# Expert layers' attention: queries and keys stored apart, the mask written by TensorE, fetches issued by SyncE

### Which function is being tuned?

```python
def _attention(x, wq, wk, wv, wo):          # 16 heads of 8
    q, k, v = ...                            # projections, split in heads
    q = q * cos + _rotate_half(q) * sin
    k = k * cos + _rotate_half(k) * sin
    scores = jnp.einsum('bhqd,bhkd->bhqk', q, k) * HEAD_DIM ** (-0.5)
    causal = jnp.triu(jnp.ones((S, S), bool), k=1)
    scores = jnp.where(causal, -jnp.inf, scores)
    attn = jax.nn.softmax(scores, axis=-1)
    out = jnp.einsum('bhqk,bhkd->bhqd', attn, v)
    return out.transpose(0, 2, 1, 3).reshape(B, S, EMBED) @ wo
```

### Which lines change?

The stack and the scratch tensor have queries and keys as an outer dimension, so that each is fetched by its own pair of DMAs, and sequence 0's first two pairs of heads by DMAs of their own. SyncE issues all fetches, between its other DMAs; the queries of a sequence are written one sequence earlier. The last steps of GpSimd's splitting are reordered, queries first. In the first steps, VectorE fills the constants of the stack and the values and splits the first keys, whose writes ScalarE issues; TensorE projects sequence 1 before the first query scores. For the mask, a matmul of a constant with the identity writes it in the diagonal blocks before the scores are accumulated on it, and one `tensor_reduce` of VectorE takes the maxima of both heads of a pair. Not shown in the diff below are the places where only a semaphore's name or an index's order follows from this.

```diff
-    b["attn_future"] = np.concatenate([np.zeros((P, 384)), (j < q) * -1e30], axis=1)
+    b["attn_future_keys"] = (j > q) * -1e30
...
                     for i, c in BY_QUERIES[u]:
-                        n = (i + 1) * P
-                        for e in range(2):
-                            last = nc.vector.tensor_tensor_reduce(rows[:, e, c:c + n], rows[:, e, c:c + n], w("attn_future")[:, 512 - n:512], -1.0, 3e38,
-                                                                  ALU.add, ALU.min, biggest[:, i, 2 * p + e:2 * p + e + 1])
+                        last = nc.vector.tensor_reduce(biggest[:, i, 2 * p:2 * p + 2], rows[:, :, c:c + (i + 1) * P], AX, ALU.max, negate=True)
...
+                def clear():
+                    for n in range(2):
+                        nc.vector.memset(stack[:, n, 1, :, :].bitcast(F32), BOTH_ONES).then_inc(set_up, 1)
+                    nc.vector.memset(vals[:, :, :], 0.0).then_inc(vals_cleared, 1)
+                    dve.wait_ge(vals_cleared, 1)
+                    nc.vector.memset(vals[:, :, VW + D:VW + D + 1], 1.0).then_inc(set_up, 1)
...
+                clear()
                 turn_products(0, 0, 0, 2)
                 turn_products(0, 1, 0, 2)
+                split_first_keys()
                 outer.statistics(dve, 1)
+                turn_products(1, 0, 0, 2)
+                turn_products(1, 1, 0, 2)
                 for p in range(4):
...
-                turn_products(1, 0, 0, 2)
-                turn_products(1, 1, 0, 2)
...
-                            if at == (1, 2) and front(s + 1):
-                                load_stacks(s + 1)
...
+                def load_stack(s, n, first, last, landed):
+                    sp.wait_ge(written[n], (s + 1) * PART_DMAS * 16)
+                    if s < 2:
+                        sp.wait_ge(set_up, 3)
+                    else:
+                        sp.wait_ge(score_done, unit(s - 2, PAIRS - 1, UNITS - 1))
+                    for e in range(2):
+                        sp.dma_start(stack[64 * e:64 * e + ROWS, s % 2, n, first:last, :].rearrange("p n c -> p (n c)"),
+                                     scratch[s % 2, n, e].rearrange("j (d n) c -> (j d) n c", n=PAIRS)[:, first:last, :].rearrange("p n c -> p (n c)")).then_inc(landed, 16)
+
+                write_parts(0, 0)
                 for n in range(2):
-                    write_parts(0, n)
+                    load_stack(0, n, 0, FIRST_PAIRS, first_pairs)
+                for n in range(2):
+                    load_stack(0, n, FIRST_PAIRS, PAIRS, stack_ready[0])
+                write_parts(1, 0)
                 send_max(0, 0)
                 for s in range(SEQS):
                     send_max(s, 1)
                     if front(s + 1):
-                        for n in range(2):
-                            write_parts(s + 1, n)
+                        load_stack(s + 1, 0, 0, PAIRS, stack_ready[(s + 1) % 2])
+                        write_parts(s + 1, 1)
+                        load_stack(s + 1, 1, 0, PAIRS, stack_ready[(s + 1) % 2])
                     for m in range(2, QUADS):
                         send_max(s, m)
                     if s + 1 < SEQS:
                         send_max(s + 1, 0)
+                    if front(s + 2):
+                        write_parts(s + 2, 0)
...
                     for i, c in BY_QUERIES[u]:
                         for e in range(2):
+                            first = c == 0
+                            mm(rows[:, e, c + i * P:c + (i + 1) * P], future[:, :], ident[:, :], start=first, stop=first, skip_group_check=not first)
+                    for i, c in BY_QUERIES[u]:
+                        for e in range(2):
                             own = slice(64 * e, 64 * e + ROWS)
-                            last = mm(rows[:, e, c:c + (i + 1) * P], stack[own, b, p, 0, i * P:(i + 1) * P], stack[own, b, p, 1, 0:(i + 1) * P],
-                                      start=True, stop=True)
+                            last = mm(rows[:, e, c:c + (i + 1) * P], stack[own, b, 0, p, i * P:(i + 1) * P], stack[own, b, 1, p, 0:(i + 1) * P],
+                                      start=False, stop=True, skip_group_check=True)
...
                 turn_rows(0)
                 project(0, 0, 4)
+                turn_rows(1)
+                project(1, 0, 4)
                 for p in range(4):
                     for u in range(UNITS):
                         query_rows(0, p, u)
                     if p == 2:
                         turn_max(0, 0)
-                turn_rows(1)
-                project(1, 0, 4)
```

More of the change, by code:

```diff
@@ L1268, in attention_stage @@
     PLACE = {j: (u, c) for u, tiles in enumerate(BY_KEYS) for j, c in tiles}
-    STACK_DMAS, PART_DMAS = 2, 6
+    STACK_DMAS, PART_DMAS, FIRST_PAIRS = 4, 6, 2
     PLACES = ((0, 3), (3, 2), (5, 1))
@@ L1276, in attention_stage @@
         outer = InputNorm(nc, ctx, k, f"attn{n_stage}_outer", 1e-5, 1e-6)
-        ident = sb("ident", [P, P], BF16)
+        ident, future = sb("ident", [P, P], BF16), sb("future", [P, P], BF16)
         xr, xrT = sb("xr", [P, TILES, P]), sb("xrT", [P, 2, 512])
         qk, turned, parts = sb("qk", [P, 2, 512]), sb("turned", [P, 2, 512]), sb("parts", [P, 2, 3, 512], BF16)
-        stack = sb("stack", [P, 2, PAIRS, 2, 512], BF16)
+        stack = sb("stack", [P, 2, 2, PAIRS, 512], BF16)
         vals = sb("vals", [P, TILES * HEADS, 3 * VW])
@@ L1286, in attention_stage @@
         normed, normedT = sb("normed", [P, TILES, P]), sb("normedT", [P, 512])
-        scratch = nc.dram_tensor(f"attn{n_stage}_scratch", (2, 2, 6, 64, 2, 512), BF16, kind="Internal").ap()
-        set_up, pool_set_up, dve_step, rec_step = sem("set_up"), sem("pool_set_up"), sem("dve_step"), sem("rec_step")
+        scratch = nc.dram_tensor(f"attn{n_stage}_scratch", (2, 2, 2, 6, 64, 512), BF16, kind="Internal").ap()
+        set_up, vals_cleared, dve_step, rec_step = sem("set_up"), sem("pool_set_up"), sem("dve_step"), sem("rec_step")
         pool_step = [sem(f"pool_step{n}") for n in range(2)]
-        xr_ready, xrT_done, xrT_ready, qk_done, qk_read, part_ready = (
-            sem(n) for n in ("xr_ready", "xrT_done", "xrT_ready", "qk_done", "qk_read", "part_ready"))
+        xr_ready, xrT_done, xrT_ready, qk_done, qk_read, first_pairs = (
+            sem(n) for n in ("xr_ready", "xrT_done", "xrT_ready", "qk_done", "qk_read", "first_pairs"))
+        part_ready, first_split = [sem(f"part_ready{n}") for n in range(2)], sem("first_split")
         written, stack_ready = [sem(f"written{n}") for n in range(2)], [sem(f"stack_ready{n}") for n in range(2)]
@@ L1313, in _ @@
                 k.await_parameters(dve, "moe")
+                nc.vector.tensor_copy(future[:, :], w("attn_future_keys"))
                 nc.vector.tensor_copy(ident[:, :], w("ident")).then_inc(set_up, 1)
@@ L1320, in turn_products @@
                         if s > 0 and r == 0:
-                            dve.wait_ge(part_ready, 2 * s - 1 + n)
+                            dve.wait_ge(part_ready[n], s)
                         out, bank, factor = ((qk, p_m, "attn_cos"), (turned, p_sum, "attn_sin"))[r]
@@ L1359, in add_input, with split_first_keys @@
                     nc.vector.tensor_tensor(h, h, p_m[:, :], ALU.add).then_inc(h_ready, 1)
+                def clear():
[4 more added lines that the diff above has]
+                    nc.vector.memset(vals[:, :, VW + D:VW + D + 1], 1.0).then_inc(set_up, 1)
+                def split_first_keys():
+                    dve.wait_ge(qk_read, 4)
+                    rest, own = qk[:, 1, :], parts[:, 1, :, :]
+                    step = Steps(dve, first_split, 0, 4)
+                    step(nc.vector.tensor_tensor(rest, rest, turned[:, 1, :], ALU.add))
+                    step(nc.vector.tensor_copy(own[:, 0, :], rest))
+                    step(nc.vector.tensor_tensor(rest, rest, own[:, 0, :], ALU.subtract))
+                    step(nc.vector.tensor_copy(own[:, 1, :], rest))
+                    nc.vector.tensor_tensor(own[:, 2, :], rest, own[:, 1, :], ALU.subtract).then_inc(part_ready[1], 1)
+                    step.end()
+                clear()
                 turn_products(0, 0, 0, 2)
                 turn_products(0, 1, 0, 2)
+                split_first_keys()
                 outer.statistics(dve, 1)
+                turn_products(1, 0, 0, 2)
+                turn_products(1, 1, 0, 2)
                 for p in range(4):
@@ L1397, in _ @@
             def _(pool):
-                def clear():
-                    for n in range(2):
[L1400 to L1403, removed]
                 def normed_row(s, t):
@@ L1432, in split @@
                         if at == 4:
-                            nc.gpsimd.tensor_tensor(parts[:, n, 2, :], rest, parts[:, n, 1, :], ALU.subtract).then_inc(part_ready, 1)
+                            nc.gpsimd.tensor_tensor(parts[:, n, 2, :], rest, parts[:, n, 1, :], ALU.subtract).then_inc(part_ready[n], 1)
```

(64 more changed lines are left out.)

### What did one profiled run look like?

How to read it: one execution, slowest core, us unless ns; L and a number is a source line. 1 busy time by engine, 2 the same in 40 slices (tenths; PEclk the granted TensorE clock), 3 DMA queues, 4 the chain that set the end, 5 groups by cost and what they waited for, 6 DMA issues and landing times. The chain is left out here.

```text
span 3482.5 us, 57709 instructions
## 1 busy us (share of the span) xinstructions
PE 2637.7 (76%) x19328; PEld 1539.0 (44%) x19328; DVE 2211.2 (63%) x6876; ACT 1517.6 (44%) x2337; POOL 737.8 (21%) x1110
## 2 busy tenths in 40 slices
PE   5886977774979999944777769946777277776896
PEld 2333645553634444421222347835666122222785
DVE  4345856667866676645766746667777467665664
ACT  2433533332545555531544546633343045445564
POOL 0000000000000000004555445320000255453643
PEclk9897999997999999975887869967776578887898
DMA  2000000000000000043233103310000142330233
GB/s 96 0 0 0 0 1 0 0 0 1 0 1 1 0 0 0 0 148 73 51 61 74 38 23 101 88 29 0 0 0 0 37 74 51 61 74 2 83 94 86
DMA packets 110657, 117.38 MB, mean 34 GB/s; under 512 B 14352, under 2 KB 102416, under 8 KB 108304
## 3 DMA queue, kind: packets, MB, share of 16 engines
q1 hardware_dynamic: 100240, 73.18, 7.7%
q10 hardware_dynamic: 2048, 25.17, 4.6%
q0 software_dynamic: 8192, 16.79, 1.7%
HBM read 60.82 MB, written 53.74 MB: 33 GB/s over the span
## 5 line engine op out<-in xcount | busy, mean ns | idle before, releaser
L1331 DVE CUSTOM_DVE_ANT_0 bank<-bank,late 128x512 f32<-128x512 f32 (+3 forms) x1024 | 473.4, 521 | 253.5 <-PE bank L1652 251.3
L1522 ACT ACTIVATE attn_weights<-bank 128x1024 f32<-128x1024 f32 (+1 forms) x384 | 338.8, 882 | 328.3 <-PE bank L1693 252.9
L1409 POOL TENSOR_SCALAR attn_xr<-x,attn_outer_mean_var,attn_outer_rstd 128x128 f32<-128x128 f32 x64 | 50.8, 797 | 1542.8 <-DVE attn_outer_rstd L294 1542.8
L1442 POOL TENSOR_SCALAR_AFFINE_SELECT attn_weights<-attn_weights 128x256 f32<-128x256 f32 x512 | 203.2, 410 | 377.4 <-ACT attn_weights L1522 373.2
L1693 PE MATMUL bank<-attn_stack 50*128 50x512 bf16 (+3 forms) x1024 | 154.4, 340 | 139.7 <-ACT attn_weights L1522 139.0
L1718 PE MATMUL bank<-attn_weights,attn_vals 128*32 128x512 f32 (+3 forms) x2048 | 238.8, 572 | 7.0 <-POOL attn_weights L1442 3.9
L1652 PE MATMUL bank<-attn_stack 48*128 48x512 bf16 (+3 forms) x1024 | 156.8, 348 | 109.1 <-DMA attn_stack<-attn_scratch 94.2
L1101 ACT ACTIVATE taylor_weights<-bank,consts 128x1024 f32<-128x1024 f32 (+1 forms) x192 | 176.3, 969 | 111.7 <-PE bank L1161 111.7
L1038 DVE SCALAR_TENSOR_TENSOR taylor_weights<-taylor_weights,early 128x1024 f32<-128x1024 f32 (+1 forms) x192 | 191.7, 1039 | 6.3 <-ACT taylor_weights L1101 2.5
L1051 DVE RECIPROCAL taylor_den<-taylor_den 128x512 f32<-128x512 f32 x32 | 107.3, 3353 | 124.7 <-ACT taylor_den L1107 124.7
L2030 DVE TENSOR_TENSOR moe_prod<-bank,moe_gate 128x384 f32<-128x384 f32 x184 | 102.5, 557 | 128.2 <-ACT moe_gate L2133 125.1
(11 more groups left out here) (442 smaller groups left out, 6011.8 us busy)
## 6 DMA issues: line engine op xcount, KB each, us to landing
attn_stack<-attn_scratch ACTq DMA_DIRECT2D x32, 768.0 KB
attn_scratch<-attn_parts SPq DMA_DIRECT2D x64, 192.0 KB
moe_xin<-slot_rows_in SPq DMA_DIRECT2D x184, 64.0 KB
slot_rows_out<-moe_result SPq DMA_DIRECT2D x184, 64.0 KB
attn_scratch<-attn_parts SPq DMA_DIRECT2D x64, 128.0 KB
attn_scratch<-attn_parts SPq DMA_DIRECT2D x64, 64.0 KB
attn_stack<-attn_max_rows SPq DMA_DIRECT2D x256, 2.0 KB
slot_rows_in<-zero SPq DMA_DIRECT2D x2, 1984.0 KB, 20.1
```

Source lines behind the costliest of these rows:

```text
L1331: last = nc.vector.tensor_tensor_reduce(rows[:, e, c:c + n], rows[:, e, c:c + n], w("attn_future")[:, 512 - n:512], -1.0, 3e38, ALU.add, A ...
L1442: last = nc.gpsimd.affine_select(own, own, [[0, 2], [1, P]], ALU.is_ge, 0.0, base=0, channel_multiplier=-1)
L1522: nc.scalar.activation(weights[:, p % SLOTS, :, FLAT[u]:FLAT[u] + USED[u]], p_score[:, :, 0:USED[u]], ACT.Exp, scale=SCALE).then_inc(weigh ...
```

### What were the times without the change?

| what | value |
| --- | --- |
| measured time, median of 3 | 3486.18 us (3483.22 to 3491.31) |
| profiled execution | 3484.32 us, span 3482.5 us |
| mean granted TensorE clock | 0.843 |
| PE busy | 2637.7 us (76%) |
| DVE busy | 2211.2 us (63%) |
| ACT busy | 1517.6 us (44%) |
| POOL busy | 737.8 us (21%) |

### Did it help?

New time over old: 0.9653, so faster.

The changed kernel takes 3365.34 us, the median of 4 runs (3352.51 to 3368.02), against 3484.7 us of the kernel before (3473.78 to 3491.31): a ratio of 0.9653, 95% interval 0.9618 to 0.9688, or 119 us less. 3352 us had been forecast, with 3300 to 3405 us as the range.

A forecast was written before the change was run, and what follows sets the result against it. VectorE and TensorE were taken to share the attention pace, with a full stop once a sequence. Gains of 2 x (51 + 14 + 2) = 134 us off 3486 gave 3352 us, range 3300 to 3405 us.

The forecast's parts named there:

- The fetch: Between attention sequences: taking the wait out of ScalarE's queue and starting queries half a sequence earlier gains 51 us a stage.
- both waits of a sequence: Attention stage: ScalarE waiting for scratch writes (37.5 us) and query scores for the late fetch (20.8 us), over 7 sequences.
- ScalarE's stop: Attention stage, once a sequence: ScalarE holds its exponentials until the 12 scratch writes have landed, 37.5 us over 7 sequences.
- The residue: Wait left in each attention sequence because the key half alone still arrives late: about 1 us.
- The first steps: Stage beginning: query scores start near 1599 instead of 1606.00 us, 5.69 us projection leaves the path; about 14 us a stage.
- The mask and the maxima: Attention scores: wider reductions save half a microsecond per pair, TensorE's mask matmuls cost 1.1 us; net 2 us gained a stage.
- The other side: Rival: TensorE truly limits, mask matmuls cost their full 279 ns, 286 us over 16 sequences, ending at 3638 us; slower 0.03.

### Why was the prediction right, and which of its steps were not?

The main cause of the 119 us is the fetch. A sequence's pace was set by a chain from the last part of the keys on GpSimd, over the scratch writes and one fetch of the queries and keys together, to the next sequence's query scores: 1685.55 to 1707.13 us, 21.6 us. In the changed kernel, where the queries are written and fetched ahead of it, it takes 14.1 us. With the fetch of the changed kernel put into the kernel before and nothing else, the time went from 3485.1 to 3382.3 us, 103 us less, on the mean 7.3 us for each of 14 sequences.

- **The fetch.** The prediction took both waits of a sequence, 8.3 us, as lost time and left 1 us of residue, 2 x 51 = 102 us. Measured 103 us. One step of it was wrong in its reason: it counted on the move out of ScalarE's queue to end ScalarE's stop, 5.4 us a sequence. With only the fetch moved from ScalarE to SyncE the kernel took 3492.8 us against 3485.1, no faster, and TensorE waited 57.2 us where ScalarE and TensorE had together waited 58.3. The sum held because it was also said that the query half starts earlier; that is what paid. Writing the queries late again, with the rest of the new fetch kept, gave 3434.1 us: about half of the gain. What was left of it is GpSimd finishing the queries first, so that their writes went out earlier (2.9 us of the chain by the traces), and a fetch in four transfers that landed 1.5 us sooner; no run has one of these two without the other. That 102 met 103 so closely is partly luck: 3.0 us a stage came at its begin, which this term did not count, sequence 1 waited 6.5 us, and in the middle of the stage a sequence gained 7.8 us and not 7.3.
- **The residue.** Forecast 1 us a sequence for which the scores still wait for the fetch. With the new fetch alone it was 9.3 / 7 = 1.3 us, in the changed kernel 15.9 / 7 = 2.3 us in the first stage and 8.4 / 7 = 1.2 us in the second, and with mask and maxima back on VectorE 0.6 us in all seven sequences of the first stage and 5.8 us in those of the second. Why more is left when TensorE writes the mask was not tried.
- **The first steps.** Forecast 14 us a stage, 7 us from query scores at 1599 instead of 1606 us and the rest from the projection moved ahead. The scores began at 1597.4 us, but the stage had begun 3.0 us sooner, so 5.6 us were gained; the first exponential came 12.7 us earlier in the stage (72.5 us after its begin, now 59.9). With first steps the only difference between two kernels, 3382.3 and 3356.8 us, they gave 25.5 us, against 28 forecast. That is near for another reason than the one given: the new fetch alone had already brought 3.0 of the 12.7 us, the first steps brought 7.9 us (69.5 to 61.6 us), and besides they ended a wait of 6.5 us of sequence 1's scores for their fetch, which the forecast did not have.
- **The mask and the maxima.** TensorE writes the mask by matmuls, and VectorE takes the maxima in four passes a pair of heads instead of eight. Forecast a net gain of 2 us a stage; measured a loss, or nothing: 5.6 us more on the kernel before (ratio 1.0017, 1.0000 to 1.0033), and 8.5 us more on the changed one (3365.3 against 3356.8, with intervals that overlap). The half microsecond per pair was right (3.6 us before, 3.14 after), but VectorE spent it waiting for TensorE: with mask and maxima alone changed, its wait for the scores grew from 98.9 to 131.3 us in 320. The four widths took 414 ns for 256 elements to 1223 ns for 1024, 1.05 ns for each further one, so wider passes save only what lies between passes. The page VectorE: DVE Perf Modes of the Trainium skill has `tensor_reduce` at its 1x rate for bf16 and fp32 and from PSUM, in the section on the perf-mode tier table. The trace, which has fp32 from PSUM only, agrees: the passes of before went at the same rate, 0.25 us for 128 elements and 0.65 us for 512, which is 1.04 ns for each further one. With the mask and maxima back on VectorE it was busy for 240.5 of 300 us, and still the kernel was no slower. The step that failed is this net gain: the forecast let the time saved on VectorE count, and it turned into waiting for TensorE.
- **The other side.** TensorE as the true limit, with 279 ns for each mask matmul and 3638 us in the end, did not come. 1024 further mask matmuls cost 10 to 15 us, so 10 to 15 ns each. They took 0.40 us for four at the full clock, their starts 80 ns apart (1687.48 us for the first of four, 1687.80 for what follows). TensorE: Matmul & The Clock Gate, in the Trainium skill, gives about 81 ns for a 128-column matmul with its weight load, in its section on the back-to-back issue gap; the trace agrees. By the page's figure 1024 of them would be 83 us, an estimate, if nothing of them were hidden. Measured were 10 to 15 us for the second 1024, so most of that was hidden.

The measured parts are 103 + 25.5 - 8.5 = 120 us. They must meet the 119 us, as each kernel differs from the next by one part; they say where the time went and are no proof of their own. 134 us had been forecast; what is missing are the mask and maxima (12.5 us, the step that failed) and the first steps (2.5 us), against 1 us more from the fetch. What sets the pace of a sequence now was not tried.

### What carries over to other kernels?

Waits in a row on two engines can be one chain: taking away the first of them (37.5 us on ScalarE) only made the second longer (from 20.8 to 57.2 us on TensorE). Follow one item from the moment it is ready to its first use and count that chain once. Moving a fetch to another queue left the chain as long as it was; what shortened it was to send ahead the half that is ready early, in transfers and in the order of the engine that prepares it. Time saved on an engine was worth nothing here while another kept its pace, even with that engine busy for 80% of the time. And the first sequences of a stage have waits of their own, which a count by sequence puts in the wrong term.

### What did the hardware show that was not expected?

More matmuls went with a higher clock at the same pace. With the mask and maxima alone added, TensorE's granted clock between 1650 and 1950 us was 0.90 against 0.82 before, with a kernel that took 0.2% longer; it was 0.89 with the fetch and first steps but no mask matmuls, 0.94 with them, and 0.97 with each of them twice. Busy time alone does not order the clocks: with only the fetch moved to SyncE TensorE was busy for 213.4 of the 300 us, less than the 228.7 of before, and its clock was 0.84. In the kernel before the clock was 1.00, the level of 2.4 GHz, from 1676 to 1686 us, where TensorE was busy for 7.2 of 10 us; it fell between 1686 and 1688 us and was 0.50, the level of 1.2 GHz, until 1700 us. It was 1.00 again from 1702 to 1706 us, after 4.9 busy us between 1696 and 1701 us. The mask matmuls fill time in which TensorE had waited, and part of what they cost came back: between 1640 and 1960 us the matmuls of the values took 96.8 us in the kernel before and 87.8 us with the mask and maxima alone added. All of that is in those of 512 columns, 886 against 705 ns on the mean; the narrower ones kept their mean within 10 ns.
